# Four graph layers in one program: the last layer norm computed in rows, and the sigmoid as a chain of three activations on one engine

## The chip, the cores and the metric

The kernel runs on one core of one Trainium2 chip. It is one program in which five engines work side by side, each through its own list of instructions in order, and wait for each other by semaphores: TensorE (PE, matmuls and transposes, writing to eight PSUM banks), VectorE (DVE), ScalarE (ACT, one function per instruction), GpSimd (POOL, which here issues the indirect gathers and scatters) and SyncE (SP, which issues the plain transfers). The metric is the device time of one execution in microseconds; a comparison takes the median of several.

## The reference

The input is `x` (100,000 nodes x 64 features) and 25,000 edges `src -> dst`, sorted by `dst`. Four layers follow, each added to its input and normalized over the 64 features:

```
x = layernorm(x + GCN2(x))                      # two graph convolutions, relu between
x = layernorm(x + CGCNN(x, edge_attr))          # gate = sigmoid(filter) * softplus(core), summed per dst,
                                                # two batch norms, softplus
x = layernorm(x + relu(batchnorm((x + agg) @ W + b)))
x = layernorm(x + sigmoid(GCN2w(x)))            # two weighted graph convolutions
layernorm(v) = (v - mean(v)) / sqrt(var(v) + 1e-5)
```

Only the 25,000 edges' endpoints differ from what a node can compute from itself. So each layer has a node part (all 100,000 nodes, as if they had no edges) and an edge part (25,000 rows, one per edge), and at the end the edge part's last row per destination overwrites the node's.

## The kernel before

**Layout.** A chunk of nodes (or a block of edges) is 1000 rows. It is kept turned: 128 partitions hold two times 64 features, 500 columns hold the rows. There are 100 chunks of nodes and 25 blocks of edges. `J` (128x128) averages over each 64 partitions in a matmul, and `C` = identity minus `J` subtracts that average. A fp32 matmul shows as two instructions in the trace, so four of them are "x8".

**A layer norm, turned** is: matmul with `C` (step `y`), square on ScalarE (`sq`), matmul with `J` (`var`), Ln and Exp with scale -0.5 on ScalarE (`lnv`, `rstd`), product on VectorE (`out`). The result has to be put in rows before it can be stored to `out` (100,000 x 64): `rows_of` makes four transposes (`row`), `rows_evac` copies the bank to `rows_out` on ScalarE (`evrow`), and SP stores it.

**A sigmoid** is made of Exp and Ln, which are in one table: VectorE makes -|z| (`neg_abs`, step `nabs`), ScalarE takes Exp and Ln(1 + .) (`sigmoid_log`, `lsig`), VectorE makes min(z, 0) - that (`sigmoid_arg`, `arg`), ScalarE takes Exp (`sigmoid_end`, `sig`).

**Stages.** The program is a row of stages, each over its chunks or blocks with four slots of buffers and of two PSUM banks: node0, e0, e1, e2, e3, e4, node1e, node1, e5, e6, e6s, node2 (first 32 chunks), e7, node2 (68 chunks, "second part"), e8. Between two stages every engine waits for all steps and transfers of the stage before (`all_done`).

**node2** takes four chunks as a group, and each engine goes over the four slots u = 0..3 step by step (`in_groups_ahead`). In one group i the lists are:

- TensorE: `y` x4, `var` x4, `hid` x4 (w31), `g` x4 (w32), `h` of group i+1 x4, `y2` x4, `var2` x4, 4 x 4 transposes.
- VectorE: `out` x4 (L1755), `relu0` x4 (L2036), then per slot `z` (adds a bias, L2039) and -|z| (L1666), `arg` x4 (L1672), `add` x4 (L1755), `vec` of group i+1 x4 (L1755), `out2` x4.
- ScalarE: `sq` x4, Ln and Exp x4, Exp and Ln of the sigmoid x4 (L1267, L1269), relu of group i+1 x4 (L1432), last Exp of the sigmoid x4 (L1274), `sq2` x4 (L1236), Ln and Exp x4 (L1242, L1244), evacuation x4 (L1259).
- SP: loads of group i+1, stores of group i.

POOL meanwhile gathers 200 tiles of 125 rows for the edge stage that comes next (L813): those for e7 during the first part, those for e8 during the second.

**e3** takes block by block (`in_turn`: at turn k an engine does its steps for blocks k, k-1, k-2). VectorE per block: `arg` (L1672) of the block before, two tensor_scalars (L1887, L1889), -|z| (L1666), max(.,0)+log (L1900), product (L1755), a segmented sum in two halves of 64 partitions (scan L1750 and copy L1752, twice), mask (L1905), statistics (L1907). ScalarE makes softplus and sigmoid with six activations. The loads bring 2 x 256 KB, the store takes 256 KB.

**e8** is likewise in turns and does the last layer norm for edges; POOL waits for `evrow` of block n and issues 8 scatters of 125 rows each into `out` (L843), 200 in all. ScalarE's evacuation waits until the scatters of block n-4 have landed (`scattered`).

## Time and profile before

| | us |
|---|---|
| median of 3 runs (lowest to highest) | 4933.49 (4924.43 to 4940.98) |
| the profiled execution's own time | 4937.33 |
| its span on the core | 4935.5 |

| engine | busy us | share | instructions |
|---|---|---|---|
| TensorE matmuls | 2947.7 | 60% | 8404 |
| GpSimd | 2574.5 | 52% | 2014 |
| VectorE | 2280.2 | 46% | 3482 |
| ScalarE | 2134.4 | 43% | 3511 |

No engine is busy for most of the span, since the stages differ in what limits them. A share of the whole says little here; each stage has to be read by itself, from its windows, from the chain of waits in it and from the timelines of its engines. The granted clock is given as a share of full speed: 1.0 is 2.4 GHz, 0.5 is 1.2 GHz. The stages that the change touches are e3 (about 2083 to 2297 us from the span's start), node2's first part (3390 to 3708), e7 between its parts (3708 to 3944), its second part (3944 to 4588) and e8 (4588 to 4935).

### The profile page before, as it was taken

Reading aid. Unit: us, or ns where it says so; the run is one execution under the profiler, and the core shown is the slowest. Engines: PE = TensorE matmul, PEld = TensorE weight load, DVE = VectorE, ACT = ScalarE, POOL = GpSimd, SP = SyncE. Lnnn points to the kernel's source line nnn. Section 1 sums busy time; section 2 is a strip of 40 time slices with the busy share of each in tenths; the row PEclk is TensorE's granted clock in tenths of the full one; section 3 lists DMA queues with packets and bytes.
Section 4 is the critical chain, followed back from the end, with each engine's and each line's share of the span. In section 5 each row is a group of like instructions: output and inputs, shape, how many; then the busy total and the mean of one; then the engine's idle time right before and its main releaser. Section 6 shows DMA issues by size and latency. Waiting matters only on the chain.

```text
span 4935.5 us, 35675 instructions
## 1 busy us (share of the span) xinstructions
PE 2947.7 (60%) x8404; PEld 1352.3 (27%) x8404; DVE 2280.2 (46%) x3482; ACT 2134.4 (43%) x3511; POOL 2574.5 (52%) x2014
## 2 busy tenths in 40 slices
PE   4999004455534546502568886678776487887562
PEld 1222002233322323200222222244333333333331
DVE  2333003333323333398446668534557655555661
ACT  2665001122111211245788882466761176676431
POOL 4777778888658778600018830004880088400387
PEclk9999555777765567755779996689896699899555
DMA  4554202222223344323534443542226422111221
GB/s 123 129 129 117 42 9 46 63 62 56 57 69 88 78 104 99 102 87 123 170 101 126 124 125 102 173 129 74 56 52 171 153 61 59 53 58 51 68 69 24
DMA packets 335387, 442.20 MB, mean 90 GB/s; under 512 B 126413, under 2 KB 272622, under 8 KB 334925
## 3 DMA queue, kind: packets, MB, share of 16 engines
q1 hardware_dynamic: 245578, 410.94, 27.7%
q0 software_dynamic: 89600, 28.96, 5.5%
q8 instruction: 72, 1.18, 0.1%
q14 instruction: 137, 1.12, 0.1%
HBM read 255.80 MB, written 213.45 MB: 95 GB/s over the span
## 4 chain that ended last, share of the span: by engine, by line
PE 17%; DVE 13%; ACT 10%; issue 8%; POOL 5%; DMA 4%; SPq 1%; POOLq 0%; DVEq 0%; ACTq 0%
PE bank L879 16%; POOL out L843 5%; DVE bufs L1750 3%; ACT bufs L1242 3%; ACT bufs L1244 2%; DVE bufs L1755 2%; DVE bufs L2039 1%; ACT bufs L1384 1%; DMA bufs<-rows 1%; ACT bufs L1432 1%; DMA tab<-rows_out 1%; ACT bufs L1386 1%; DVE bufs L2036 1%; PE bank L869 1%; DVE bufs L1672 1%
## 5 line engine op out<-in xcount | busy, mean ns | idle before, releaser
L813 POOL DMA_INDIRECT ring<-tab,idx_slot x1000 | 1316.7, 1317 | 1616.6 <-issue 597.0
L879 PE MATMUL bank<-bufs,mats 128*128 128x500 f32 (+1 forms) x1650 | 724.6, 657 | 201.3 <-DVE bufs L1755 66.1
L879 PE MATMUL bank<-bufs,C 128*128 128x500 f32 x900 | 624.8, 839 | 326.6 <-DVE bufs L1755 325.6
L1236 ACT ACTIVATE bufs<-bank,cols 128x500 f32<-128x500 f32 x300 | 200.6, 675 | 778.0 <-PE bank L892 504.9
L1660 DVE SCALAR_TENSOR_TENSOR bufs<-bank,cols,bufs 128x500 f32<-128x500 f32 x300 | 221.5, 738 | 670.8 <-ACT bufs L1244 670.8
L879 PE MATMUL bank<-bufs,J 128*128 128x500 f32 x950 | 479.5, 639 | 65.0 <-ACT bufs L1236 47.8
L1242 ACT ACTIVATE bufs<-bank,cols 128x500 f32<-128x500 f32 x575 | 384.4, 669 | 185.9 <-PE bank L879 170.7
L843 POOL DMA_INDIRECT out<-rows_out,idx_last x200 | 242.3, 1211 | 422.2 <-issue 422.2
L879 PEld LDWEIGHTS bank<-bufs,mats 128*128 128x128 f32 (+1 forms) x1650 | 249.8, 201 | 555.5 <-issue 353.3
L879 PEld LDWEIGHTS bank<-bufs,C 128*128 128x128 f32 x900 | 215.3, 265 | 635.5 <-issue 558.7
L1755 DVE TENSOR_TENSOR bufs<-bufs 128x500 f32<-128x500 f32 x500 | 325.6, 678 | 122.0 <-ACT bufs L1274 50.9
L862 PE MATMUL bank<-ident,ring 125*128 125x125 f32 x600 | 138.1, 376 | 397.4 <-issue 221.1
L1244 ACT ACTIVATE bufs<-bufs 128x500 f32<-128x500 f32 x575 | 356.2, 619 | 18.3
L1750 DVE TENSOR_TENSOR_SCAN bufs<-same_raw,carry,bank 64x500 f32<-64x500 bf16 x200 | 250.3, 1251 | 115.4 <-PE bank L862 109.4
L1755 DVE TENSOR_TENSOR bufs<-bank,bufs 128x500 f32<-128x500 f32 x200 | 135.8, 679 | 359.1 <-ACT bufs L1244 359.1
L799 POOL DMA_INDIRECT slots<-slot_stats,idx_last x200 | 238.1, 1190 | 121.2 <-issue 121.2
L805 POOL DMA_INDIRECT src_info<-slots,idx_src x200 | 255.4, 1277 | 74.9 <-issue 71.9
L813 POOL DMA_INDIRECT ring<-in_x,idx_src x200 | 259.2, 1296 | 61.0 <-issue 61.0
L813 POOL DMA_INDIRECT rows<-in_x,idx_dst x200 | 259.2, 1296 | 61.0 <-issue 61.0
L879 PEld LDWEIGHTS bank<-bufs,J 128*128 128x128 f32 x950 | 182.4, 203 | 343.6 <-issue 305.2
L869 PE MATMUL bank<-ident,bufs 128*125 128x128 f32 x1100 | 205.6, 315 | 95.1 <-DVE bufs L1755 40.5
L1236 ACT ACTIVATE bufs<-bank 128x500 f32<-128x500 f32 x275 | 161.4, 587 | 202.9 <-PE bank L879 202.0
(209 smaller groups left out, 4146.3 us busy)
## 6 DMA issues: line engine op xcount, KB each, us to landing
x<-bufs SPq DMA_DIRECT2D x250, 250.0 KB
bufs<-x SPq DMA_DIRECT2D x250, 250.0 KB
tab<-rows_out SPq DMA_DIRECT2D x125, 250.0 KB
bufs<-in_xt SPq DMA_DIRECT2D x100, 250.0 KB
out<-rows_out SPq DMA_DIRECT2D x100, 250.0 KB
ring<-tab,idx_slot POOLq DMA_INDIRECT x1000, 3.1
rows<-own SPq DMA_DIRECT2D x50, 250.0 KB
ring<-xr SPq DMA_DIRECT2D x50, 250.0 KB
```

Of the source, the lines that this page charges most:

```text
L799: po.indirect_dma_start(SLOTS, bass.IndirectOffsetOnAxis(ap=idx_last[:, c:c + 1], axis=0), slot_rows[:, c, :], None, bounds_check=NODES - ...
L805: po.indirect_dma_start(src_info[:, c, :], None, SLOTS, bass.IndirectOffsetOnAxis(ap=idx_src[:, c:c + 1], axis=0), bounds_check=NODES - 1, ...
L813: po.indirect_dma_start(dst[:, place(t), :], None, source, bass.IndirectOffsetOnAxis(ap=index(t), axis=0), bounds_check=bound, oob_is_err= ...
L843: po.indirect_dma_start(out, bass.IndirectOffsetOnAxis(ap=idx_last[:, c:c + 1], axis=0), rows_out[:, u, place(t), :], None, bounds_check=N ...
L869: last = nc.tensor.transpose(dst[0:TILE, 128 * j:128 * j + 128], value[:, TILE * j:TILE * j + TILE], ident[:, :])
L879: return mm(dst, w, v, start=True, stop=True)
L1236: act(P.B[buf][:, u, :], at_bank(P, u, k), ACT.Square, bias=bias).then_inc(P.s(sq), 1)
L1242: act(P.B[buf][:, u, :], at_bank(P, u, k), ACT.Ln, bias=K["eps"]).then_inc(P.s(lnv), 1)
L1244: act(P.B[buf][:, u, :], P.B[buf][:, u, :], ACT.Exp, scale=-0.5).then_inc(P.s(name), 1)
L1660: ins = v.scalar_tensor_tensor(out=P.B[out][:, u, :], in0=at_bank(P, u, ky), scalar=bias, in1=P.B[rs][:, u, :], op0=ALU.add, op1=ALU.mult)
L1750: part(2 * h + 1, v.tensor_tensor_scan(out=out[lo, :], data0=keep[lo, :], data1=msg[lo, :], initial=carry[lo, 0:1], op0=ALU.mult, op1=ALU. ...
L1755: return v.tensor_tensor(out, a, b, op)
```

## The change

1. **The last layer norm (node2, e8) is computed in rows.** `centred_rows` takes the sum in its turned form as the weights and `C` as the moving data: four matmuls give (v - mean) with rows on 125 partitions, eight rows of 64 features each, in one bank. ScalarE squares it from the bank into `scaled` (125x512), VectorE sums over 64 (`TENSOR_REDUCE`, 125x8), ScalarE takes Ln and Exp of the 125x8 sums, and VectorE multiplies the bank by that, spread over 64, into `rows_out`. `y2`, `var2`, the transposes, the full-width Ln and Exp, `out2` turned and the evacuation are gone. SP and POOL wait for `out2`; in e8 the wait for landed scatters moves from ScalarE to VectorE. TensorE's `y` of the next group now waits for `out2` of this one, because both use bank 1 of the slot.
2. **The sigmoid** is exp(-ln(1 + exp(-z))), three activations in a row on ScalarE. So that exp stays finite, z is held at -40 or above: in node2 by the `z` instruction (its second operation is a max), in e8 by a Relu of z + 40 on ScalarE (`pos`). `neg_abs` and `sigmoid_arg` are gone.
3. **e3 likewise:** both arguments are held by Relu on ScalarE (now seven activations), VectorE loses `arg`, one tensor_scalar and -|z|, and max(.,0)+log becomes max(z, log). Three 128x1 instructions are added ahead of the stage.

```diff
+            def centred_rows(P, u, k, buf):
+                for j in range(4):
+                    last = one(bank[8 // P.slots * u + k][0:TILE, 128 * j:128 * j + 128],
+                               P.B[buf][:, u, TILE * j:TILE * j + TILE], C[:, :])
+                return last
...
-                        P.free(pe, "evrow", i, u)
+                        P.free(pe, "out2", i, u)
                         P.wait(pe, "vec", P.at(i, u))
                         one(at_bank(P, u, 1), C[:, :], P.B["b"][:, u, :]).then_inc(P.s("y"), 1)
...
-                        if more:
-                            P.wait(pe, "act", P.at(i + 1, u))
                         P.wait(pe, "add", P.at(i, u))
-                        one(at_bank(P, u, 0), C[:, :], P.B["o0"][:, u, :]).then_inc(P.s("y2"), 1)
-                    for u in us:
-                        variance(P, i, u, 1, "sq2", "var2", "lnv2", "g")
-                    for u in us:
-                        rows_of(P, i, u, 0, "o1", "out2")
+                        centred_rows(P, u, 1, "o0").then_inc(P.s("row"), 1)
...
-            in_turn(pe, P_e8, [(0, tr), (2, y), (2, var), (3, rows)])
+            in_turn(pe, P_e8, [(0, tr), (2, rows)])
...
+            def sigmoid(P, i, u, buf, bias=0.0):
+                n = P.at(i, u)
+                act(P.B[buf][:, u, :], P.B[buf][:, u, :], ACT.Exp, scale=-1.0, bias=bias).then_inc(P.s("lsig"), 1)
                 P.wait(ac, "lsig", n, 1)
+                act(P.B[buf][:, u, :], P.B[buf][:, u, :], ACT.Ln, bias=1.0).then_inc(P.s("lsig"), 1)
+                P.wait(ac, "lsig", n, 2)
+                act(P.B[buf][:, u, :], P.B[buf][:, u, :], ACT.Exp, scale=-1.0).then_inc(P.s("sig"), 1)
+
+            def row_square(P, i, u, k):
+                P.free(ac, "red", i, u)
+                P.wait(ac, "row", P.at(i, u))
+                act(flat_rows(scaled[:, u]), bank[8 // P.slots * u + k][0:TILE, :], ACT.Square).then_inc(P.s("sq2"), 1)
+
+            def row_root(P, i, u):
+                n = P.at(i, u)
+                P.wait(ac, "red", n)
+                act(root_rows[:, u, :], root_rows[:, u, :], ACT.Ln, scale=1.0 / D, bias=K["eps"][0:TILE]).then_inc(P.s("ln2"), 1)
+                P.wait(ac, "ln2", n)
+                act(root_rows[:, u, :], root_rows[:, u, :], ACT.Exp, scale=-0.5).then_inc(P.s("rstd2"), 1)
...
-                act(P_e3.B["b"][:, u, :], P_e3.B["in1"][:, u, :], ACT.Abs, scale=K["s1c"], bias=K["t1c"]).then_inc(P_e3.s("act"), 1)
+                act(P_e3.B["b"][:, u, :], P_e3.B["in1"][:, u, :], ACT.Relu, scale=K["n1c"], bias=K["l1c"]).then_inc(P_e3.s("act"), 1)
...
-                sigmoid_log(P_e3, i, u, P_e3.B["a"][:, u, :], P_e3.B["g2"][:, u, :])
+                act(P_e3.B["a"][:, u, :], P_e3.B["in0"][:, u, :], ACT.Relu, scale=K["s1f"], bias=K["l1f"]).then_inc(P_e3.s("pos"), 1)
+                P_e3.wait(ac, "pos", n)
+                sigmoid(P_e3, i, u, "a", K["limit"])
-            in_turn(ac, P_e3, [(1, end), (0, logs)])
+            in_turn(ac, P_e3, [(0, logs)])
...
                     for u in us:
-                        sigmoid_log(P, i, u, P.B["in1"][:, u, :], P.B["in1"][:, u, :])
+                        P.wait(ac, "z", P.at(i, u))
+                        sigmoid(P, i, u, "e")
                     if more:
                         for u in us:
                             relu(i + 1, u)
                     for u in us:
-                        sigmoid_end(P, i, u, P.B["e"][:, u, :], P.B["e"][:, u, :], "add")
-                    for u in us:
-                        square(P, i, u, 0, 0.0, "g", "y2", "sq2", "var2")
-                    for u in us:
-                        rstd(P, i, u, 1, "c", "var2", "lnv2", "rstd2", "out2")
-                    for u in us:
-                        rows_evac(P, i, u, 0)
+                        row_square(P, i, u, 1)
+                    for u in us:
+                        row_root(P, i, u)
...
-            in_turn(ac, P_e8, [(1, end), (2, sq), (2, root), (3, evrow), (0, log)])
+            in_turn(ac, P_e8, [(3, root), (1, sig), (2, sq)])
...
+            def row_sums(P, i, u):
+                P.wait(dv, "sq2", P.at(i, u))
+                v.reduce_sum(root_rows[:, u, :], scaled[:, u], mybir.AxisListType.X).then_inc(P.s("red"), 1)
+
+            def row_normal(P, i, u, k):
+                P.wait(dv, "rstd2", P.at(i, u))
+                tt(rows_out[:, u], bank_rows(P, u, k), root_rows[:, u, :].unsqueeze(2).to_broadcast([TILE, TILES, D]),
+                   ALU.mult).then_inc(P.s("out2"), 1)
...
-            in_turn(dv, P_e3, [(1, arg), (0, z), (2, sums)])
+            in_turn(dv, P_e3, [(0, z), (1, sums)])
...
+                    for u in us:
+                        row_sums(P, i, u)
                     for u in us:
-                        P.wait(dv, "rstd2", P.at(i, u))
-                        tt(P.B["o1"][:, u, :], at_bank(P, u, 0), P.B["c"][:, u, :], ALU.mult).then_inc(P.s("out2"), 1)
+                        P.stored(dv, "st", i, u)
+                        row_normal(P, i, u, 1)
...
-            in_turn(dv, P_e8, [(0, weigh), (1, arg), (2, add), (0, sums), (3, normal)])
+            in_turn(dv, P_e8, [(0, weigh), (2, add), (3, square_sums), (0, sums), (3, normal)])
```

What the change moves on the engines, at three places. A row is a line of the kernel, the operation, what it writes and reads, its size, the semaphores it waits for, and how many such follow each other.

VectorE, one group of node2 (second part), before, from `out` to `add`:

```order
L1755 TENSOR_TENSOR bufs<-bank,bufs 128x500 [waits rstd] x4
L2036 TENSOR_SCALAR bufs<-bank,cols 128x500 [waits hid] x4
L2039 TENSOR_SCALAR bufs<-bank,cols 128x500 [waits g]
L1666 SCALAR_TENSOR_TENSOR bufs<-bufs 128x500 [waits z]
L2039 TENSOR_SCALAR bufs<-bank,cols 128x500 [waits g]
L1666 SCALAR_TENSOR_TENSOR bufs<-bufs 128x500 [waits z]
L2039 TENSOR_SCALAR bufs<-bank,cols 128x500 [waits g]
L1666 SCALAR_TENSOR_TENSOR bufs<-bufs 128x500 [waits z]
L2039 TENSOR_SCALAR bufs<-bank,cols 128x500 [waits g]
L1666 SCALAR_TENSOR_TENSOR bufs<-bufs 128x500 [waits z]
L1672 SCALAR_TENSOR_TENSOR bufs<-bufs 128x500 [waits lsig] x4
L1755 TENSOR_TENSOR bufs<-bufs 128x500 [waits sig] x4
```

and now, from `out` to the first `out2`; lines are those of the changed kernel:

```order
L1754 TENSOR_TENSOR bufs<-bank,bufs 128x500 [waits row,rstd] x4
L2032 TENSOR_SCALAR bufs<-bank,cols 128x500 [waits g,hid] x4
L2035 TENSOR_SCALAR bufs<-bank,cols 128x500 [waits g] x4
L1754 TENSOR_TENSOR bufs<-bufs 128x500 [waits sig] x4
L1754 TENSOR_TENSOR bufs<-bufs 128x500 [waits act,ld0]
L1754 TENSOR_TENSOR bufs<-bufs 128x500 [waits act,ld1]
L1754 TENSOR_TENSOR bufs<-bufs 128x500 [waits act,ld2]
L1754 TENSOR_TENSOR bufs<-bufs 128x500 [waits act,ld3]
L1666 TENSOR_REDUCE root_rows<-scaled 125x8 [waits sq2] x4
L1754 TENSOR_TENSOR rows_out<-bank,root_rows 125x512 [waits rstd2,st0]
```

The four -|z| and the four `arg` are gone; between `vec` of the next group and `out2` the row sums stand.

TensorE, one group of node2 (second part), before, from `y` to the first transpose:

```order
L879 MATMUL bank<-bufs,C 128x500 [waits vec,evrow] x4
L879 MATMUL bank<-bufs,J 128x500 [waits sq,lnv] x4
L879 MATMUL bank<-bufs,mats 128x500 [waits out] x4
L879 MATMUL bank<-bufs,mats 128x500 [waits relu0] x4
L879 MATMUL bank<-bufs,mats 128x500 [waits ld0]
L879 MATMUL bank<-bufs,mats 128x500 [waits ld1]
L879 MATMUL bank<-bufs,mats 128x500 [waits ld2]
L879 MATMUL bank<-bufs,mats 128x500 [waits ld3]
L879 MATMUL bank<-bufs,C 128x500 [waits add,act] x4
L879 MATMUL bank<-bufs,J 128x500 [waits sq2,lnv2] x4
L869 MATMUL bank<-ident,bufs 125x128 [waits out2,evrow]
```

and now, from `y` to the centring of slot 0 in rows:

```order
L881 MATMUL bank<-bufs,C 128x500 [waits vec,out2] x4
L881 MATMUL bank<-bufs,J 128x500 [waits sq,lnv] x4
L881 MATMUL bank<-bufs,mats 128x500 [waits out] x4
L881 MATMUL bank<-bufs,mats 128x500 [waits relu0] x4
L881 MATMUL bank<-bufs,mats 128x500 [waits ld0]
L881 MATMUL bank<-bufs,mats 128x500 [waits ld1]
L881 MATMUL bank<-bufs,mats 128x500 [waits ld2]
L881 MATMUL bank<-bufs,mats 128x500 [waits ld3]
L881 MATMUL bank<-C,bufs 125x128 [waits add]
L881 MATMUL bank<-C,bufs 125x128 x3
```

Eight matmuls over 500 columns and sixteen transposes are replaced by sixteen matmuls over 128 columns, and they come straight after `h`.

VectorE, one block of e3 before:

```order
L1672 SCALAR_TENSOR_TENSOR bufs<-bufs 128x500 [waits lsig,sig]
L1887 TENSOR_SCALAR bufs<-bufs,cols 128x500 [waits ld0]
L1889 TENSOR_SCALAR bufs<-bufs,cols 128x500 [waits msg]
L1666 SCALAR_TENSOR_TENSOR bufs<-bufs 128x500 [waits lsig,msg]
L1900 SCALAR_TENSOR_TENSOR bufs<-bufs 128x500 [waits act,sig]
L1755 TENSOR_TENSOR bufs<-bufs 128x500 [waits vec]
L1750 SCALAR_TENSOR_TENSOR bufs<-same_raw,carry,bufs 64x500 [waits vec]
L1752 COPY carry<-bufs 64x1 [waits scan]
L1750 SCALAR_TENSOR_TENSOR bufs<-same_raw,carry,bufs 64x500 [waits scan]
L1752 COPY carry<-bufs 64x1 [waits scan]
L1905 SCALAR_TENSOR_TENSOR bufs<-same_raw,bufs 128x500 [waits st2,scan]
L1907 BN_STATS stats_u<-bufs 128x6 [waits out]
```

and now:

```order
L1889 TENSOR_SCALAR bufs<-bufs,cols 128x500 [waits ld3]
L1754 TENSOR_TENSOR bufs<-bufs 128x500 [waits act,msg]
L1754 TENSOR_TENSOR bufs<-bufs 128x500 [waits sig,vec]
L1749 SCALAR_TENSOR_TENSOR bufs<-same_raw,carry,bufs 64x500 [waits vec]
L1751 COPY carry<-bufs 64x1 [waits scan]
L1749 SCALAR_TENSOR_TENSOR bufs<-same_raw,carry,bufs 64x500 [waits scan]
L1751 COPY carry<-bufs 64x1 [waits scan]
L1900 SCALAR_TENSOR_TENSOR bufs<-same_raw,bufs 128x500 [waits st2,scan]
L1902 BN_STATS stats_u<-bufs 128x6 [waits out]
```

Twelve instructions a block have become nine.

## Rows read from the trace of the kernel before

**Rows 1.** Windows by stage: stretch, length, busy (instructions), clock, DMA share, GB/s.
```profile
2083.00:2297.00 214.00, 0.56 (x2) 0.50 (x2) 197.39 (x320) 94.03 (x156) 0.00 (x0) 0.51 0.29 91
2305.00:2430.00 125.00, 77.96 (x200) 35.70 (x200) 70.06 (x100) 104.90 (x175) 0.00 (x0) 0.75 0.65 191
3944.00:4588.00 644.00, 510.46 (x1224) 226.56 (x1224) 349.18 (x544) 443.94 (x748) 263.51 (x200) 0.91 0.20 56
4588.00:4935.00 347.00, 174.86 (x400) 85.86 (x400) 163.71 (x250) 105.00 (x175) 242.28 (x200) 0.51 0.24 56
```

**Rows 2.** Timeline (start, length, operation, count), second part of node2, VectorE.
```profile
4260.85 0.73 DVE L2039 TENSOR_SCALAR bufs<-bank,cols 128x500 f32<-128x500 f32 x1
...
4270.99 4.93 DVE L1755 TENSOR_TENSOR bufs<-bufs 128x500 f32<-128x500 f32 x8 [2.20 <-ACT bufs L1274]
...
4284.41 0.68 DVE L1755 TENSOR_TENSOR bufs<-bank,bufs 128x500 f32<-128x500 f32 x1 [0.54 <-ACT bufs L1244]
...
4298.39 0.73 DVE L2039 TENSOR_SCALAR bufs<-bank,cols 128x500 f32<-128x500 f32 x1
```

**Rows 3.** Timeline of the same group, ScalarE.
```profile
4262.39 0.62 ACT L1267 ACTIVATE bufs<-bufs 128x500 f32<-128x500 f32 x1 [4.75 <-DVE bufs L1666]
4263.04 0.62 ACT L1269 ACTIVATE bufs<-bufs 128x500 f32<-128x500 f32 x1
...
4267.65 2.73 ACT L1432 ACTIVATE bufs<-bank,cols 128x500 f32<-128x500 f32 x4
4270.27 2.15 ACT L1274 ACTIVATE bufs<-bufs 128x500 f32<-128x500 f32 x4
```

**Rows 4.** Timeline of the same group, TensorE.
```profile
4271.82 6.64 PE L879 MATMUL bank<-bufs,C 128*128 128x500 f32 x8 [5.60 <-DVE bufs L1755]
...
4285.74 3.52 PE L879 MATMUL bank<-bufs,C 128*128 128x500 f32 x8
4289.10 3.52 PE L879 MATMUL bank<-bufs,J 128*128 128x500 f32 x8
```

**Rows 5.** Timeline: first group, last group, last evacuation of the second part.
```profile
3963.38 0.73 DVE L2039 TENSOR_SCALAR bufs<-bank,cols 128x500 f32<-128x500 f32 x1
...
4561.21 0.73 DVE L2039 TENSOR_SCALAR bufs<-bank,cols 128x500 f32<-128x500 f32 x1
...
4583.47 0.60 ACT L1259 ACTIVATE rows_out<-bank 125x512 f32<-125x512 f32 x1 [0.17 <-PE bank L869]
```

**Rows 6.** Timeline of e3, VectorE, one block and the next one's start.
```profile
2189.51 0.66 DVE L1672 SCALAR_TENSOR_TENSOR bufs<-bufs 128x500 f32<-128x500 f32 x1
2190.08 0.54 DVE L1887 TENSOR_SCALAR bufs<-bufs,cols 128x500 f32<-128x500 f32 x1
...
2191.23 0.68 DVE L1666 SCALAR_TENSOR_TENSOR bufs<-bufs 128x500 f32<-128x500 f32 x1
2191.83 0.67 DVE L1900 SCALAR_TENSOR_TENSOR bufs<-bufs 128x500 f32<-128x500 f32 x1
...
2197.51 0.66 DVE L1672 SCALAR_TENSOR_TENSOR bufs<-bufs 128x500 f32<-128x500 f32 x1
```

**Rows 7.** Groups by form, a timeline row of e6s, a page group: nearest rows for new work.
```profile
L1750 DVE TENSOR_TENSOR_SCAN bufs<-same_raw,carry,bank 64x500 f32<-64x500 bf16 x200 | 250.3, 1251 | 115.4 <-PE bank L862 109.4 <-DMA bufs<-x2d 2.3
...
L1579 DVE TENSOR_REDUCE viol<-same_raw 100x1 f32<-100x250 f32 x1 | 0.4, 414 | 0.0
...
3293.65 3.76 PE L879 MATMUL bank<-mats,bufs 128*125 128x128 f32 x32 [0.41 <-ACT bufs L1422]
...
L813 POOL DMA_INDIRECT ring<-tab,idx_slot x1000 | 1316.7, 1317 | 1616.6 <-issue 597.0
```

**Rows 8.** Timeline of e8: first normalized block, first and last scatter.
```profile
4626.09 0.67 DVE L1658 TENSOR_TENSOR bufs<-bank,bufs 128x500 f32<-128x500 f32 x1
...
4629.73 1.24 POOL L843 DMA_INDIRECT out<-rows_out,idx_last  x1 [361.56 <-issue]
...
4931.43 1.19 POOL L843 DMA_INDIRECT out<-rows_out,idx_last  x1 [0.30 <-issue]
```

118 lines of the change are left out of this document (46 added, 72 removed).

## The prediction

> **What bounds the kernel now.** I began with the windows by stage. Their clock column and the engines' busy times show that the four stages touched have four different limits [rows 1]. In e3 VectorE is busy for 197.4 of 214 us: it is the bound, ScalarE has half the stage free. In node2's second part no engine is the bound: in 644 us TensorE is busy 510, ScalarE 444, VectorE 349. That is a loop of waits, and only the timelines of its engines say how long the loop is. In e8 POOL is busy for 242 of 347 us; the rest is what comes before its first scatter and 0.3 us between two.
>
> Next I followed one group of node2 in the timelines, starting where VectorE does its first `z` (called 0 here; the row stands at 4260.85) [rows 2]. z(0) to z(0) of the next group is 37.54 us, and over 17 groups of the second part it is (4561.21 - 3963.38)/16 = 37.36 [rows 5]. The loop falls into two parts: from z(0) to the first `y` matmul of the next group (4260.85 to 4285.74, 24.9 us) and from `y` to the next z(0) (4285.74 to 4298.39, 12.65 us) [rows 2, 4]. The first part is the sigmoid and the last layer norm, which the change rebuilds; the second is left as it is. The first part holds a second thing: TensorE idles 5.6 us before `y2`, and then takes 6.64 us for four matmuls that take 3.52 us a little later, as at 1.2 against 2.4 GHz [rows 4]. So 3.1 us of the 24.9 are clock.
>
> **e3.** VectorE's block starts at 2189.51 and the next at 2197.51: 8.00 us, all back to back. The change takes out `arg` (to 2190.08: 0.57), one of two tensor_scalars (2190.08 to 2191.23 is both: 0.57 each) and -|z| (to 2191.83: 0.60) [rows 6]. That is 1.75, and max+log keeps its length as a plain max. The new block is 6.25 us. ScalarE now has seven activations in a chain instead of six. A dependent one starts 0.65 after its forerunner (4262.39 to 4263.04) [rows 3]; with scale or bias from a column I give 0.8 to four of them: about 5.1, at the most 7 x 0.8 = 5.6, so it stays under 6.25 and is hidden; were the cover gone, every us over 6.25 would cost 25. Transfers must now bring 768 KB in 6.25 us, 123 GB/s, where another stage moved 191 GB/s [rows 1]. Nothing else is late. The first product has to wait for one chain of 5 us, which is about what the two turns of lead cost before; three 128x1 instructions add 0.6. So 25 x 1.75 = 43.8, less nothing that I can see: **-43.8 us**.
>
> **node2, the part from z(0) to `y`.** Times from z(0):
> - z of slot 0 ends at 0.75 and ScalarE starts the chain of slot 0 at 0.8. Exp, Ln, Exp: 0.65 + 0.65, and 0.52 to the next slot's first (the step between independent activations, from 2.15 for four) [rows 3]. That is 1.82 a slot, 7.3 for four, to 8.05. The round over VectorE and back (5.45 of -|z|, then `arg`) is gone, but so is the overlap: twelve activations run where eight did before the relu.
> - relu of the next group x4: 2.62 (4267.65 to 4270.27) [rows 3], to 10.7. Meanwhile VectorE adds, the last at 8.2 to 8.9, and TensorE centres in rows. The nearest row is 32 matmuls of 128 columns for four slots in 3.76 us, 0.94 a slot [rows 7], 1.9 at the slow clock. The last is ready at 9.9 to 10.9, before ScalarE asks for it at 12.2. It is hidden by the relu; with that cover gone it would cost about 2 us a group.
> - squares x4 on ScalarE at 0.52: 10.7 to 12.8, the first done at 11.3. VectorE has finished `vec` (4th starts at 10.8) and starts the first row sum at 11.4.
> - row sums x4. The trace has no reduction over an inner 64. The nearest is one of 250 elements, 0.414 us [rows 7], 1.6 ns an element, which makes 0.69 for 512, like VectorE's other full-width operations (0.68), whose step is 0.61 (4.93 for eight) [rows 2]. From above, the scan takes 1.25 for 500 [rows 7]. I take 0.6, since the reduction's own row is nearer: to 13.8.
> - the roots on 125x8 instead of 128x500. At full width two dependent activations are 1.3 [rows 3], the first ready at 14.1, and `y` 0.3 later; below nothing is excluded, since it is work in the loop. For 8 columns I take 0.5, ready at 13.3 behind the squares.
> - the product, 0.68 as at 4284.41 [rows 2]: VectorE 13.8 to 14.5. It also waits for the stores of the group before, issued some 30 us earlier. `y` starts at **14.65**.
>
> So the part shrinks from 24.9 to 14.65. But the clock's 3.1 us doesn't vanish. TensorE is now idle from about 10 to 14.65, after a thin stretch of centring matmuls, and the first thing behind the gap is `y`. In place of `y2`, `y` will be slow. What I count is (24.9 - 3.1) - 14.65 = 7.1 us, rounded to 7.0 a group. 16 intervals here and 7 in the first part make 23: **-161 us**, period 30.4.
>
> The last group of each part has no relu behind it. Before, z(0) to the end of the last evacuation is 4561.21 to 4584.07, 22.9 us [rows 5]. Now: sigmoids to 8.15, add 8.9, centring 10 to 11, square, sum, root, product 2.6 more: 13.1. Twice -9.8: **-19.6 us**.
>
> SP is passed only once: its stores now wait for `out2`, which lies 0.5 to 1 us ahead of where the copies would have ended, and its loads stay behind the stores with some 15 us until `h` asks for them.
>
> **What the shorter first part uncovers.** POOL gathers for e7 beside it: 200 of 1.32 us [rows 7] with 0.3 between, some 320 us, which before were as long as the part (318 us). Now some 55 us of them fall into e7. e7 asks for block k only 8 to 9 us after block k-1, and starts with 20 blocks ready, so it never waits for POOL. But some 35 gathers of 32 KB, 1.1 MB, share its transfers: nothing at the least, 5.9 us at 191 GB/s [rows 1]. I take **+2**.
>
> **e8.** Scatters run from 4629.73 to 4931.43 without a wait [rows 8]; POOL keeps its pace, so only the first one's start counts. The first product on VectorE stood at 4626.09; four turns of weigh, transposes and scans come before it, each now without -|z| (0.6), while `arg` stood beside the transposes and the new row sum nearly so: about 2.8 earlier with the steps between. Then four transposes (some 1.2 at the slow clock) and an evacuation of 0.6 [rows 5] lay between that product and the first scatter: 1.9 less. **-4.7 us**. Above it VectorE waits in `out2` for landed scatters and holds the scans queued behind it. A turn is below 8 us and POOL's block is 12, so POOL doesn't notice.
> By the Trainium skill (GPSIMD Engine Reference, Specifications) GpSimd shares its SBUF interface with VectorE, and instructions with two SBUF inputs contend with it. The change takes two of these out of every block of e8. The first scatter took 1.24 and the last 1.19 [rows 8]; were all of that contention, the page would make the sum some 4 us better. I leave it out.
>
> **Sum.** -43.8 - 161 - 19.6 + 2 - 4.7 = -227.1. The profiled execution took 4937.3, 4 above the median of 4933.5; it becomes 4710, and I leave the 4 within the rounding: **4710 us**, 4.6% faster. About 0.3% is what a measurement of this kernel can tell from no change.
>
> **Rivals.**
> (a) *The gap doesn't slow TensorE.* `y` then runs as at 4285.74, and 23 x 3.1 = 71 us more are gained: 4639. For it: centring matmuls fill part of what was an empty gap. Against: 5.6 us of idling slowed the matmuls behind it, and 4.7 is not much less [rows 4]. 6%.
> (b) *The row sum goes as the scan does*, 1.25 instead of 0.6: four of them before the first product, +2.6 a group, 60 us, and 3 for the ends: 4773. For it: 64 elements at a time is a shape that no row has. Against: the row of 0.414. 6%. The Trainium skill (VectorE: DVE Perf Modes, Rules for kernel authors) calls tensor_reduce the slowest operation of that engine and advises against it in a hot path. It sides with (b); the reduction's row here doesn't, being no slower than other fp32 operations an element.
> (c) *Slower than before: TensorE stays at 1.2 GHz through all of node2.* e8 shows this: clock 0.51 with TensorE busy for 175 of 347 us in small pieces, against 0.91 in node2 [rows 1]. A group would need 20 matmuls of 1.66 = 33 us, 7.5 for centring, and 2.2 from the last centring to `y`: 43, +5.6 over 37.4, 129 us for 23. With e3, the ends, e7 and e8 (-66) that is +63: 5000. It decides when the clock costs 12.9 us a group or more (37.4 + 66/23 = 40.3, less 27.4 without any slow matmul). Against: `var`, `hid`, `g` and `h` still follow each other closely for some 15 us, as they do before at full clock. 3%.
> (d) *A wait that I don't see* gives back up to half of node2's gain, e.g. `y` bound to the product, or loads behind late stores: up to 4790. 7%. The same chance covers the change doing in e3 less than it says, with ScalarE as the new bound.
>
> **Chances.** Forecast 78%; (a) 6, (b) 6, (c) 3, (d) 7. The forecast's own range comes from the clock: the slow stretch may cost 1.9 to 5 a group instead of 3.1 (-28 to +44), and the root 7 in all. So 4682 to 4755. The range reaches to (b): 4680 to 4773. It leaves out (a), (c) and part of (d). Faster by over 0.3%: 96%; within: 1%; slower: 3%.
>
> **What would show it.** In e3 VectorE's block at 6.25 us with ScalarE idling. In node2 z(0) to z(0) at 30.4; `y` of 6.6 us behind a gap of some 4.7; the row sum at 0.6 a step; the first product 14 us behind z(0). POOL's first scatter 32 us after e8 begins instead of 37. e7 no longer than 240 us. It is wrong if the period is above 32 or TensorE's clock in node2 falls below 0.8.

## The result and the profile after

| | before | changed |
|---|---|---|
| median of the runs, us | 4933.56 (4924.43 to 4940.98) | 4694.42 (4681.75 to 4701.84) |
| ratio, 95% interval | 1 | 0.9516 (0.9500 to 0.9532) |
| span of the profiled execution, us | 4935.5 | 4692.5 |

The forecast was 4710 us. A second series of the changed kernel (below) gave the same ratio.

The stages as windows of the changed kernel (columns as in [rows 1]: stretch, length, busy us and instructions of each engine, granted clock, DMA share, GB/s): e3, node2's second part, e8.

```profile
2091.00:2250.00 159.00, 0.00 (x0) 0.00 (x0) 148.91 (x226) 118.61 (x175) 0.00 (x0) 0.50 0.34 107
3842.00:4352.00 510.00, 410.20 (x1224) 202.87 (x1224) 306.95 (x476) 349.89 (x680) 263.84 (x200) 0.90 0.26 71
4352.00:4692.00 340.00, 89.34 (x400) 82.08 (x400) 148.39 (x225) 89.15 (x175) 239.52 (x200) 0.53 0.24 57
```

Against [rows 1], node2's part is 134 us shorter at nearly the same clock (0.90 against 0.91), and e3 is still VectorE's. One block of e3 on VectorE, from one tensor_scalar to the next, answers to [rows 6]:

```profile
2101.05 0.52 DVE L1889 TENSOR_SCALAR bufs<-bufs,cols 128x500 f32<-128x500 f32 x1
2101.61 1.39 DVE L1754 TENSOR_TENSOR bufs<-bufs 128x500 f32<-128x500 f32 x2
2103.03 1.25 DVE L1749 TENSOR_TENSOR_SCAN bufs<-same_raw,carry,bufs 64x500 f32<-64x500 bf16 x1
...
2107.29 0.53 DVE L1889 TENSOR_SCALAR bufs<-bufs,cols 128x500 f32<-128x500 f32 x1
```

The block is 6.24 us, with no idle time: ScalarE's chain of seven activations is hidden.

One group of node2's second part, VectorE first (columns: start, length, engine, line, operation, out<-in, count, and idle time before with its releaser). It answers to [rows 2]; L2035 is `z`, L1666 the row sum, and the last of the L1754 rows is the product into `rows_out`:

```profile
4158.41 2.79 DVE L2035 TENSOR_SCALAR bufs<-bank,cols 128x500 f32<-128x500 f32 x4
...
4169.87 2.46 DVE L1666 TENSOR_REDUCE root_rows<-scaled 125x8 f32<-125x512 f32 x4
4172.24 2.47 DVE L1754 TENSOR_TENSOR rows_out<-bank,root_rows 125x512 f32<-125x512 f32 x4
...
4187.18 2.79 DVE L2035 TENSOR_SCALAR bufs<-bank,cols 128x500 f32<-128x500 f32 x4
```

ScalarE in the same group: the relu of the next group, the squares, and the root of slot 0:

```profile
4166.44 2.73 ACT L1436 ACTIVATE bufs<-bank,cols 128x500 f32<-128x500 f32 x4
4169.05 2.07 ACT L1271 ACTIVATE scaled<-bank 125x512 f32<-125x512 f32 x4
4170.96 0.35 ACT L1277 ACTIVATE root_rows<-root_rows,cols 125x8 f32<-125x8 f32 x1
4171.34 0.21 ACT L1279 ACTIVATE root_rows<-root_rows 125x8 f32<-125x8 f32 x1
```

TensorE in this group and at the `y` of the next one, which answers to [rows 4]: centring in rows (`bank<-C,bufs`), then `y` (`bank<-bufs,C`) and `var` (`bank<-bufs,J`):

```profile
4163.61 3.02 PE L881 MATMUL bank<-C,bufs 128*125 128x128 f32 x24
4167.30 1.14 PE L881 MATMUL bank<-C,bufs 128*125 128x128 f32 x8 [0.67 <-DVE bufs L1754]
4172.98 5.07 PE L881 MATMUL bank<-bufs,C 128*128 128x500 f32 x8 [4.54 <-DVE rows_out L1754]
4177.89 3.52 PE L881 MATMUL bank<-bufs,J 128*128 128x500 f32 x8
...
4201.75 6.04 PE L881 MATMUL bank<-bufs,C 128*128 128x500 f32 x8 [4.54 <-DVE rows_out L1754]
...
4231.49 6.53 PE L881 MATMUL bank<-bufs,C 128*128 128x500 f32 x8 [4.54 <-DVE rows_out L1754]
```

The gap ahead of `y` is 4.54 us in every group, released by VectorE's first product, and `y` behind it takes 5.07, 6.04 and 6.53 us in turn instead of 3.52. The windows of the gap, of these three `y` and of what follows the first show the granted clock (the number behind POOL's):

```profile
4168.44:4172.98 4.54, 0.00 (x0) 0.00 (x1) 4.54 (x9) 4.34 (x14) 0.00 (x0) 0.95 0.01 2
4172.98:4178.05 5.07, 5.07 (x9) 2.43 (x10) 1.74 (x3) 1.76 (x3) 0.00 (x0) 0.71 0.33 87
4178.05:4187.00 8.95, 8.67 (x21) 3.23 (x20) 5.04 (x8) 5.44 (x9) 0.00 (x0) 1.00 0.54 181
4201.75:4207.80 6.05, 6.05 (x9) 2.74 (x10) 1.74 (x3) 1.76 (x3) 0.00 (x0) 0.59 0.40 122
4231.50:4238.00 6.50, 6.50 (x9) 2.84 (x10) 1.73 (x3) 1.76 (x3) 0.00 (x0) 0.55 0.44 133
```

The clock is at its lower level (1.2 GHz) for a part of `y` that differs from group to group, and back at 2.4 GHz behind it.

VectorE's `z` in the first and the last group of the second part, and the two clearings of `carry` at which e7 begins and ends:

```profile
3596.83 0.06 DVE L1801 MEMSET carry<- 128x1 f32 x1 [11.20 <-DMA out<-rows_out]
3841.61 0.06 DVE L1801 MEMSET carry<- 128x1 f32 x1 [16.71 <-DMA own<-scaled]
...
3862.16 2.02 DVE L2035 TENSOR_SCALAR bufs<-bank,cols 128x500 f32<-128x500 f32 x3
...
4335.89 1.38 DVE L2035 TENSOR_SCALAR bufs<-bank,cols 128x500 f32<-128x500 f32 x2
```

So the mean period is (4335.89 - 3862.16)/16 = 29.61 us, against 37.36 [rows 5].

Where the 243 us between the two spans went, stretch by stretch (the ends of node2's parts run from the last group's z(0) to the last copy or product, e8 from VectorE's first weighing):

| stretch | before | after | difference | forecast |
|---|---|---|---|---|
| up to e3 | 2093.70 | 2091.06 | -2.6 | 0 |
| e3, from its clearing of `carry` to its last aggregate | 205.71 | 161.30 | -44.4 | -43.8 |
| on to node2's first z(0) | 1114.6 | 1112.1 | -2.4 | 0 |
| 7 + 16 intervals of node2 | 857.6 | 681.0 | -176.6 | -161 |
| ends of its two parts | 45.7 | 27.7 | -18.1 | -19.6 |
| e7 | 234.2 | 244.8 | +10.6 | +2 |
| e7 to z(0) | 21.4 | 20.6 | -0.8 | 0 |
| e8, to the last scatter | 338.5 | 330.1 | -8.4 | -4.7 |

### The profile page after: what moved, and what is told of

It reads as the page before. It is cut to its first block, busy times and chain, and to the rows that moved or that the text cites. A ratio compares the mean times of both kernels' runs of the same rounds, so it can differ in the third digit from the quotient of the medians.

```text
span 4692.5 us, 34461 instructions
## 1 busy us (share of the span) xinstructions
PE 2701.6 (58%) x8404; PEld 1307.1 (28%) x8404; DVE 2159.6 (46%) x3286; ACT 2006.2 (43%) x3436; POOL 2572.2 (55%) x2014
## 3 DMA queue, kind: packets, MB, share of 16 engines
q1 hardware_dynamic: 245578, 410.94, 28.8%
## 4 chain that ended last, share of the span: by engine, by line
PE 14%; DVE 14%; ACT 12%; issue 5%; POOL 5%; DMA 4%; SPq 1%; POOLq 0%; DVEq 0%; ACTq 0%
PE bank L881 13%; POOL out L845 5%; DVE bufs L1749 4%; DVE bufs L1754 3%; ACT bufs L1238 3%; ACT bufs L1240 2%; DMA bufs<-rows 2%; ACT bufs L1263 1%; ACT bufs L1265 1%; ACT bufs L1388 1%; ACT bufs L1261 1%; DVE bufs L2032 1%; DVE root_rows L1666 1%; ACT bufs L1390 1%; DMA tab<-rows_out 1%
## 5 line engine op out<-in xcount | busy, mean ns | idle before, releaser
L881 PE MATMUL bank<-bufs,C 128*128 128x500 f32 x650 | 467.0, 863 | 269.8 <-DVE bufs L1754 164.3
L1232 ACT ACTIVATE bufs<-bank,cols 128x500 f32<-128x500 f32 x300 | 200.3, 675 | 783.3 <-PE bank L894 504.8
L1754 DVE TENSOR_TENSOR bufs<-bufs 128x500 f32<-128x500 f32 x525 | 355.8, 681 | 158.7 <-ACT bufs L1265 87.0
L845 POOL DMA_INDIRECT out<-rows_out,idx_last x200 | 239.5, 1198 | 283.2 <-DMA bufs<-x3d 222.6
L881 PE MATMUL bank<-bufs,J 128*128 128x500 f32 x700 | 337.6, 617 | 43.6 <-ACT bufs L1232 26.4
L1238 ACT ACTIVATE bufs<-bank,cols 128x500 f32<-128x500 f32 x450 | 301.0, 669 | 119.9 <-PE bank L881 104.7
L881 PEld LDWEIGHTS bank<-bufs,C 128*128 128x128 f32 x650 | 160.5, 276 | 512.5 <-issue 359.3
L1240 ACT ACTIVATE bufs<-bufs 128x500 f32<-128x500 f32 x450 | 278.7, 619 | 14.3
L864 PEld LDWEIGHTS bank<-ident,ring 125*128 125x128 f32 x600 | 100.0, 198 | 571.7 <-issue 550.8
L864 PE MATMUL bank<-ident,scaled 125*128 125x125 f32 x100 | 27.3, 428 | 323.5 <-DVE rows_out L1754 323.5
L881 PEld LDWEIGHTS bank<-bufs,J 128*128 128x128 f32 x700 | 130.0, 196 | 233.7 <-issue 203.9
L881 PEld LDWEIGHTS bank<-mats,bufs 128*125 128x125 f32 x1200 | 157.9, 209 | 92.7 <-issue 63.7
```

What stands on the lines that cost most here:

```text
L845: po.indirect_dma_start(out, bass.IndirectOffsetOnAxis(ap=idx_last[:, c:c + 1], axis=0), rows_out[:, u, place(t), :], None, bounds_check=N ...
L864: last = nc.tensor.transpose(dst[:, TILE * j:TILE * j + TILE], rows[:, 128 * j:128 * j + 128], ident[0:TILE, 0:TILE])
L881: return mm(dst, w, v, start=True, stop=True)
L1232: act(P.B[buf][:, u, :], at_bank(P, u, k), ACT.Square, bias=bias).then_inc(P.s(sq), 1)
L1238: act(P.B[buf][:, u, :], at_bank(P, u, k), ACT.Ln, bias=K["eps"]).then_inc(P.s(lnv), 1)
L1240: act(P.B[buf][:, u, :], P.B[buf][:, u, :], ACT.Exp, scale=-0.5).then_inc(P.s(name), 1)
```

## The experiments

The question is which part of the change is worth what, whether the gap ahead of `y` is what slows it, and what lengthens e7.

**1. The sigmoid alone in node2, on the kernel before.** e3, e8 and the last layer norm stay as before.

```diff
-                        sigmoid_log(P, i, u, P.B["in1"][:, u, :], P.B["in1"][:, u, :])
+                        P.wait(ac, "z", P.at(i, u))
+                        sigmoid(P, i, u, "e")
...
-                        sigmoid_end(P, i, u, P.B["e"][:, u, :], P.B["e"][:, u, :], "add")
...
-                        own(P, "z", P.at(i, u), v.tensor_scalar(P.B["e"][:, u, :], at_bank(P, u, 1), K["b32"], None, ALU.add))
-                        neg_abs(P, i, u, P.B["in1"][:, u, :], P.B["e"][:, u, :])
+                        v.tensor_scalar(P.B["e"][:, u, :], at_bank(P, u, 1), K["b32"], -LIMIT, ALU.add, ALU.max)\
+                         .then_inc(P.s("z"), 1)
```

> The kernel before with only node2's sigmoid replaced by the chain of three activations (e3, e8 and the turned layer norm as before). Theory (the loop of waits from z to y sets the time): the adds end earlier, but y2 of slot 0 still waits for the relu of the next group, at 8.8 us behind z(0) instead of 11.0; period 37.4 to about 35.2, z(0) to y 24.9 to 22.8; 23 x 2.1 = 49 us, time about 4885. Rival (node2's gain comes from the layer norm alone, the sigmoid's round over VectorE was hidden): period 37.4, time 4934. A second rival: TensorE's shorter idle time also gives the clock back, 3 us more a group, time about 4815.

Measured: 4841.99 us (4834 to 4848), ratio 0.9819 (0.9797 to 0.9841), 88 us less than the kernel before. That is more than the theory and less than the second rival: the period is 34.09 instead of 37.36, 75 us in 23 intervals, and the ends of the two parts are some 9 us shorter. TensorE there:

```profile
4162.96 11.30 PE L880 MATMUL bank<-bufs,mats 128*128 128x500 f32 x24
4177.73 5.32 PE L880 MATMUL bank<-bufs,C 128*128 128x500 f32 x8 [3.46 <-ACT bufs L1442]
```

The gap ahead of `y2` has shrunk from 5.60 to 3.46 us, and `y2` takes 5.32 instead of 6.64. 1.3 us of the 3.3 that a group lost are therefore the slow matmuls.

**2. The last layer norm in rows alone in node2.** The sigmoid, e3 and e8 stay as before.

```diff
-                        one(at_bank(P, u, 0), C[:, :], P.B["o0"][:, u, :]).then_inc(P.s("y2"), 1)
-                    for u in us:
-                        variance(P, i, u, 1, "sq2", "var2", "lnv2", "g")
-                    for u in us:
-                        rows_of(P, i, u, 0, "o1", "out2")
+                        centred_rows(P, u, 1, "o0").then_inc(P.s("row"), 1)
...
-                        square(P, i, u, 0, 0.0, "g", "y2", "sq2", "var2")
-                    for u in us:
-                        rstd(P, i, u, 1, "c", "var2", "lnv2", "rstd2", "out2")
-                    for u in us:
-                        rows_evac(P, i, u, 0)
+                        row_square(P, i, u, 1)
+                    for u in us:
+                        row_root(P, i, u)
```

> The kernel before with only node2's last layer norm in rows (e3, e8 and the sigmoid as before). Theory: last add at 12.6 us behind z(0), row sums behind vec from 15.1, first product ends at 18.2, y at 18.3; with a slow y of 2 to 3 us the period is about 33.5 to 34; 23 x 3.6 plus 10 for the ends is about 95 us, time about 4840. With e1 that makes 49 + 95 = 144 of the 195 that the change brought in node2 and its ends, so the two parts together bring some 50 us more than one by one. Rival (parts add up, nothing is shared): e1 and e2 together bring 195, time of this one about 4790. Rival (slow centring matmuls, 1.9 us a slot, come on the path here): y at about 20, time about 4880.

Measured: 4810.84 us (4799 to 4829), ratio 0.9753 (0.9730 to 0.9775), 119 us less. Periods of 30.75 and 34.1 come mixed, mean (4454.31 - 3929.49)/16 = 32.80. The two kinds of group on TensorE:

```profile
4143.43 5.13 PE L880 MATMUL bank<-C,bufs 128*125 128x128 f32 x32 [5.44 <-DVE bufs L1779]
4150.63 3.62 PE L880 MATMUL bank<-bufs,C 128*128 128x500 f32 x8 [2.06 <-DVE rows_out L1779]
...
4174.25 6.75 PE L880 MATMUL bank<-C,bufs 128*125 128x128 f32 x32 [5.51 <-DVE bufs L1779]
4183.07 5.32 PE L880 MATMUL bank<-bufs,C 128*128 128x500 f32 x8 [2.06 <-DVE rows_out L1779]
```

Behind a gap of 5.4 to 5.5 us the centring matmuls come either at 5.13 us with a `y` of 3.62, or at 6.75 with a `y` of 5.32. 1.6 + 1.7 is the difference between the two periods, so the clock makes up all of it. The time lies between the theory (4840) and the first rival (4790).

The two edits give 3.3 and 4.6 us a group alone and 7.75 together. In the periods as measured the gains add up, and the theory that the two together bring some 50 us more than one by one is out.

**3. e3's part alone.** The edit is the e3 part of the diff above: ScalarE's chain of seven activations, the plain max on VectorE, and three 128x1 instructions.

> The kernel before with only the stage e3 changed. Theory: VectorE bounds e3, its block goes from 8.00 to 6.25 us, the stage loses 44 us and nothing else moves: 4889. Rival (part of the 44 is lost again or comes from elsewhere, as the 5.5 us that the changed kernel was faster outside the stages it touches): 4889 plus or minus 5, and e2 or e4 differ from the kernel before. A gain below 35 would speak for transfers or ScalarE as the new bound.

Measured: 4893.26 us (4889.7 to 4898.7), ratio 0.9926 (0.9906 to 0.9945), 37 us less, and in the second series (experiment 12) 4894.77. Within e3 all 44.5 us are there: 161.25 us from the clearing to the aggregate. e7 gives some back, of which more below.

**4. The row sums of node2 twice.** An additional sum into a spare tile, whose result nothing reads, ahead of each; the rest is the changed kernel.

```diff
+                v.reduce_sum(spare_rows[:, u, :], scaled[:, u], mybir.AxisListType.X)
                 v.reduce_sum(root_rows[:, u, :], scaled[:, u], mybir.AxisListType.X).then_inc(P.s("red"), 1)
```

> The changed kernel, with each row sum of node2 done twice (the first result is not used). Theory (y of the next group waits for the first product, which stands behind four row sums on VectorE): z(0) to y goes from 14.6 to 17.0, 4 x 0.6 a group; 23 groups plus the two ends make 58 us, time about 4752. Rival (y is bound by something else, e.g. vec or ScalarE, and the row sums are covered): no change, 4694. In between: the clock of the slow y takes up a part, since its costs varied from 1.5 to 2.5 us a group.

Measured: 4753.02 us (4740 to 4760), ratio 0.9635 (0.9612 to 0.9658), 58 us more than the changed kernel and as the theory had it (4752). The period is (4395.48 - 3886.39)/16 = 31.82, +2.21 for four sums of 0.6. The sums are on the path: `y` waits for the first product, queued behind all of them.

```profile
4152.90 1.14 PE L882 MATMUL bank<-C,bufs 128*125 128x128 f32 x8 [0.68 <-DVE bufs L1757]
4160.94 5.63 PE L882 MATMUL bank<-bufs,C 128*128 128x500 f32 x8 [6.91 <-DVE rows_out L1757]
```

Note the slow matmuls: behind 6.91 us of idling `y` takes 5.63, 5.14 and 6.59 us in turn, no more than behind 4.54. A longer gap doesn't cost in proportion. The windows of this gap and of the `y` behind it show why:

```profile
4154.05:4160.94 6.89, 0.00 (x0) 0.00 (x0) 6.89 (x13) 4.70 (x14) 5.54 (x4) 0.80 0.06 5
4160.94:4166.57 5.63, 5.62 (x9) 2.58 (x10) 1.74 (x3) 1.76 (x3) 4.60 (x4) 0.64 0.34 90
```

The clock fell well before the gap was over: 0.80 in it, 0.73 and 0.69 in the next two, against 0.95, 0.79 and 0.90 in three gaps of 4.54 us of the changed kernel. The part of the slow stretch that falls into the gap costs nothing.

**5. The changed kernel again**, as the companion of the next three.

> The changed kernel itself, beside the next three on the same chip. All theories: 4694 within 0.3%. It says how much of a difference of 5 to 10 us between the next ones can be trusted, and whether e7 lasts 245 us again (234 in the kernel before).

Measured: 4694.81 us (4689.8 to 4700.5), ratio 0.9516 (0.9500 to 0.9532), e7 244.1 us.

**6. 40 chunks instead of 32 in node2's first part**, so that POOL's gathers for e7 end beside it.

```diff
-NODE2_EARLY = 32
+NODE2_EARLY = 40
```

> The changed kernel with 40 chunks of node2 ahead of e7 instead of 32 (60 behind instead of 68; same work in all). Theory (e7 is 10.6 us longer because POOL's gathers, which the shorter first part no longer covers, fall into it and share its transfers): the first part lasts 59 us longer, the gathers end with it, e7 is back at 234 to 236 and the time is 9 us less, 4685. Rival (e7 is longer for another reason, e.g. how its loads line up): e7 stays at 243 to 246, time 4694.

Measured: 4695.46 us (4686.9 to 4696.1), ratio 0.9512 (0.9496 to 0.9528): no difference. One gather is left in e7 instead of 38, and e7 takes 242.4 us, not 234.

**7. Filler matmuls ahead of `y`.** Behind the centring of a group TensorE multiplies `C` with 500 columns of weights, once a slot (four matmuls, x8 in the trace), into the bank that the relu of the next group has just left. Nothing reads them.

```diff
+                    if more:
+                        for u in us:
+                            P.wait(pe, "act", P.at(i + 1, u))
+                            for _ in range(1):
+                                one(at_bank(P, u, 0), C[:, :], filler)
```

> The changed kernel; in node2 TensorE makes, behind the centring matmuls, one matmul of 500 columns per slot whose result nobody reads (it waits for the next group's relu of that slot). Theory (y is slow only because TensorE idled 4.5 us ahead of it): the idle time shrinks to some 1.3 us, y takes 3.5 us instead of 5.1 to 6.0, the period is 27.3 instead of 29.6; 23 x 2.3 = 53 us, time about 4641. Rival (the clock falls already in the thin stretch of centring matmuls, and the four extra ones run at 1.66 each): they end at about 17.5 behind z(0), y begins 3 us later, period 31 to 33, time about 4750.

Measured: 4639.38 us (4633.5 to 4642.4), ratio 0.9400 (0.9385 to 0.9416), 55 us less than the changed kernel. The period is 27.32 in all 23 intervals, where the changed kernel went through 28.8, 29.7 and 30.2.

```profile
4156.25 1.14 PE L881 MATMUL bank<-C,bufs 128*125 128x128 f32 x8 [0.67 <-DVE bufs L1761]
4157.22 3.52 PE L881 MATMUL bank<-mats,C 128*128 128x500 f32 x8
4161.93 3.62 PE L881 MATMUL bank<-bufs,C 128*128 128x500 f32 x8 [1.19 <-DVE rows_out L1761]
```

From the first group of the second part to the last the granted clock never falls:

```profile
3864.00:4284.00 420.00, 387.54 (x1223) 189.50 (x1222) 275.95 (x429) 314.34 (x611) 231.46 (x178) 1.00 0.29 80
```

`y` starts no earlier and takes 3.62 us. Four matmuls that compute nothing of use shorten a group by 2.3 us: the gap was what slowed `y`.

**8. Filler and 40 chunks.**

> e7 with 40 chunks ahead of e7 as in e6. If both theories hold the gains add up, nearly: with a period of 27.3 ten groups last 273 + 20 us, a little less than POOL's 316 us of gathers, so a few of them still fall into e7: 4632 to 4636. If only the clock theory holds: 4641.

Measured: 4636.65 us (4633.4 to 4638.4), ratio 0.9398 (0.9382 to 0.9414): 2.7 us less than with the filler alone, which its intervals don't tell from nothing. e7 takes 241.0 us with 13 gathers inside, against 247.2 with 47.

**9. The kernel before, profiled again.**

> The kernel before, unchanged, profiled a second time, for stage e7 alone. It took 234.2 us in the profile of before (3707.86 to 3942.03, from one clearing of `carry` to the next), but 244.8 and 244.1 in two profiles of the changed kernel, 242.3 with the sigmoid alone and with the rows alone, and 246.5 with e3 alone, where no gather of POOL falls into e7 at all. Theory: e7 is bound by its loads and differs from execution to execution, and the 234.2 was a short one: this profile shows 240 to 247. Rival: e7 takes 234 to 236 again, so that it is the edits, through something other than the gathers, that lengthen it by 8 us or more.

Measured: e7 takes 233.8 us (one execution, 4929.22 us), so the rival is right as far as it says that 234 is not a chance of one execution. That the edits lengthen e7 is not shown by it.

```profile
3698.32 0.06 DVE L1802 MEMSET carry<- 128x1 f32 x1 [11.96 <-DMA out<-rows_out]
3932.16 0.06 DVE L1802 MEMSET carry<- 128x1 f32 x1 [16.99 <-DMA own<-scaled]
```

**10. Filler, 40 chunks, and the end of a group turned round by slot**: slot 1 is squared ahead of the root of slot 0, and summed ahead of the product of slot 0. VectorE's part of the edit is shown; ScalarE's list is turned round in the same way.

```diff
-                    for u in us:
-                        row_sums(P, i, u)
-                    for u in us:
-                        P.stored(dv, "st", i, u)
-                        row_normal(P, i, u, 1)
+                    for k in range(len(us) + 1):
+                        if k < len(us):
+                            row_sums(P, i, k)
+                        if k:
+                            P.stored(dv, "st", i, k - 1)
+                            row_normal(P, i, k - 1, 1)
```

> The changed kernel with the filler matmuls, 40 chunks in the first part of node2, and the end of a group turned round by slot: ScalarE squares slot 1 before it takes the root of slot 0, and VectorE sums slot 1 before it multiplies slot 0, and so on. The filler products are not used; the rest is computed in full. The kernel without the new order took 4636.65 us at a period of 27.32 us in node2, 14.3 of it from z(0) to y. Theory: there the four sums and four products of VectorE stand in a row (4.9 us) and y waits for the first product behind all four sums; turned round, the first product comes behind two sums, y starts 1.1 us earlier and so does everything behind it: 23 intervals by 1.1 = 25, about 4611. Rival: TensorE's other work or ScalarE takes over, since y of slot 1 to 3 still waits for its own product at 1.2 us a slot and the square behind y for all of them: then under 0.4 us a group, 4628 or more, or nothing.

Measured: 4631.62 us (4628.55 to 4633.81), ratio 0.9397 (0.9374 to 0.9421). The period is 27.01, only 0.31 less.

```profile
4171.62 3.52 PE L881 MATMUL bank<-mats,C 128*128 128x500 f32 x8
4175.32 4.32 PE L881 MATMUL bank<-bufs,C 128*128 128x500 f32 x8 [0.17 <-DVE rows_out L1762]
```

`y` does start 1.0 us earlier after z(0) (13.56 instead of 14.57), but its four slots now wait for the products one by one and take 4.32 us. 0.7 of 1.0 is given back, as the rival said. The ratio is the lowest of all, and no different from that of experiments 7 and 8.

**11. The filler alone, on the kernel before**, ahead of `y2`.

```diff
                             h(i + 1, u)
+                        for u in us:
+                            P.wait(pe, "act", P.at(i + 1, u))
+                            one(at_bank(P, u, 0), C[:, :], filler)
```

> The kernel before with the filler alone: one matmul of 500 columns by each of the 2 halves a slot, 8 in a group (3.5 us), behind `h` of the next group and ahead of y2, whose bank they write before y2 does; nothing reads them. In before y2 took 6.64 us behind an idle gap of 5.60, against 3.52 for the same 8 matmuls without one. Theory: the gap alone makes y2 slow, so 3.1 us a group go, less up to 0.3 for fillers that reach into y2's start: period 37.4 to 34.3 to 34.5, 23 intervals by 2.8 to 3.1 = 64 to 71, about 4866 (4855 to 4872). The filler then gives the kernel before 65 us and the changed one 55, so the change itself is worth 225 to 232 us rather than 239 once TensorE is kept busy. Rival: the slow matmuls come from y2 standing behind fine-grained work rather than from the gap, or ScalarE and VectorE set the pace of y2's followers: under 1 us a group, 4910 or more.

Measured: 4877.07 us (4871.24 to 4881.86), ratio 0.9894 (0.9867 to 0.9920), 53 us less and some 10 short of the theory. The mean period is 34.84; three groups in four have 34.5 and the fourth 36.2 to 36.3.

```profile
4087.03 3.62 PE L879 MATMUL bank<-mats,C 128*128 128x500 f32 x8 [2.29 <-ACT bufs L1437]
4090.49 3.52 PE L879 MATMUL bank<-bufs,C 128*128 128x500 f32 x8
...
4121.60 5.32 PE L879 MATMUL bank<-mats,C 128*128 128x500 f32 x8 [2.30 <-ACT bufs L1437]
4126.75 3.52 PE L879 MATMUL bank<-bufs,C 128*128 128x500 f32 x8
```

2.3 us of idling are left ahead of the filler. In the fourth group the filler itself is slow, and `y2`, queued behind it, starts 1.7 us later. The filler takes 53 us from the kernel before and 55 from the changed one, so between the two filled kernels the change is worth 238 us, as without the filler (239), and not the 225 to 232 expected.

With these periods the slow matmuls can be taken out of experiments 1 and 2 too, as an estimate: 34.5 for the kernel before (the groups whose filler ran fast), 34.1 - 1.8 = 32.3 with the sigmoid alone, 30.75 with the rows alone (the fast groups), 27.3 with both. That is 2.2 and 3.8 alone and 7.2 together. So the waits alone do favour having both, by some 1.2 us a group, and the clock's share hid it in the periods as measured.

**12. e3's part alone again**, for e7.

> The kernel with e3's part alone a second time, for stage e7. Its first profile had e7 at 246.5 us (3657.08 to 3903.57), with node2 as in before and no gather of POOL inside e7; before has 234.2 and 233.8 in two profiles and 233.9 with filler matmuls in node2. Theory: e7 has more than one pace and an execution falls into one or the other, so that this profile may show 234 to 240 and the time moves towards 4889 (-44 us of e3 alone). Rival: the length belongs to the kernel, as two profiles of before and two of the changed kernel suggest (244.8 and 244.1): 245 to 248 again and 4893 again, and then something of e3's edit lengthens e7, 1250 us later, by 12 us, which neither gathers nor node2 explain.

Measured: 4894.77 us (4891.28 to 4896.97), ratio 0.9926 (0.9909 to 0.9943).

```profile
3659.64 0.06 DVE L1812 MEMSET carry<- 128x1 f32 x1 [12.58 <-DMA out<-rows_out]
3899.40 0.06 DVE L1812 MEMSET carry<- 128x1 f32 x1 [17.25 <-DMA own<-scaled]
```

e7 takes 239.8 us here and took 246.5 in the first profile: 6.7 us between two executions of one kernel. The two ran on different chips, so this may be the chip as well as the execution.

## Why the prediction held, and where it did not

**e3** (-43.8 forecast): -44.4 in the changed kernel and -44.5 in both profiles of the part alone. The block is 6.24 us where 6.25 was worked out.

**node2, z(0) to `y`** (14.65 us forecast): 14.57 (4158.41 to 4172.98). The steps came as worked out: row sums start at 11.46 (11.4) and cost 0.6 each, the first product stands at 13.83 (13.8). The root on 125x8 is hidden behind the squares and sums: its first two activations take 0.35 and 0.21 us. Experiment 4 confirms what waits for what. Rival (d), a wait not seen, did not come.

The Trainium skill (VectorE: DVE Perf Modes, Rules for kernel authors) speaks for a dear row sum. This trace doesn't agree for this shape: 678 ns a sum over 125 of them, like the 0.68 of the multiplications at 125x512.

```profile
L1666 DVE TENSOR_REDUCE root_rows<-scaled 125x8 f32<-125x512 f32 x125 | 78.6, 678 | 0.3
```

Rival (b) is out.

**The clock** (3.1 us a group forecast, as before): the mechanism was right, the size was off. A gap ahead of `y` does slow it (experiment 7, and rival (a) is out), but by 1.5, 2.5 and 3.0 us in turn, on average 2.3, as the period falls from 29.61 to 27.32 with the filler. This is the term that makes the period 29.61 instead of 30.4, and with it -176.6 instead of -161. It was read from one row, 6.64 us behind 5.60 [rows 4], and carried over whole; the kernel before has a `y2` of 5.25 us (at 3974.25) at the start of the second part, behind 5.50, and reaches 6.6 only some groups later. The prediction's own range (1.9 to 5) holds the 2.3. Rival (c) is out too: the clock of the part stayed at 0.90.

**The ends** (-19.6): -18.1. Both are 13.83 us instead of 13.1: the square of slot 3 waits until 4346.02 for its centring matmuls.

**e7** (+2 for the gathers that fall into it): +10.6 between the two profiles, and 244.8 us where the prediction wanted no more than 240. This is the step that failed: it had the stage untouched but for its transfers shared with the gathers. The gathers explain some 2 us of it by experiment 6, as forecast; the other 8 had no term. The 38 that fall into e7 moved 0.33 MB there by the records of their queue, not the 1.1 MB of the prediction. Time of e7 and gathers that start inside it:

| kernel | e7, us | gathers inside |
|---|---|---|
| before, again, with filler | 234.2, 233.8, 233.9 | 0, 0, about 10 |
| e3 alone, again | 246.5, 239.8 | 0, 0 |
| sigmoid alone, rows alone | 242.3, 242.3 | 17, 21 |
| changed, again | 244.8, 244.1 | 38, 38 |
| 40 chunks | 242.4 | 1 |
| sums twice | 245.0 | 25 |
| filler; with 40 chunks; turned round | 247.2, 241.0, 237.8 | 47, 13, about 20 |

With none inside e7 was anything from 233.8 to 246.5, and taking 37 of 38 away gave 2 us. What e7 waits for is its loads, `bufs<-rows`, in pieces of 11 to 12.5 us on the chain of waits, in all of these kernels. The pace of the blocks bound by them is 9.0 us in before (27.0 for three) and 9.4 to 9.8 in the first profile of e3 alone. One kernel gave 246.5 and 239.8 (experiment 12). That before, before again and before with filler all gave 234, and every other kernel 238 to 247, is not explained; what settles a kernel into the one pace or the other stays open.

A rival that no run tests is the chip. Experiments 1 to 4 ran on one (242.3 to 246.5), 5 to 8 on a second (241.0 to 247.2), 9 to 11 on a third (233.8, 237.8, 233.9) and 12 on a fourth (239.8), and no chip is on record for the first two profiles, so kernel and chip are mixed in this table. Against the chip as the whole cause stand the medians, each against the kernel before in the same series: e3 alone gains 37 and 35 us where its stage gains 44.5, and the changed kernel 240 where e3, node2 and e8 gain 247. So 7 to 10 us are lost outside the changed stages in three series; they fit e7, but medians don't say in which stage they are lost.

**e8** (-4.7): -8.4. The first scatter comes 31.15 us after VectorE's first weighing (4358.38 to 4389.53), as the 32 that the prediction asked for; before it was 36.84, so -5.7 instead of -4.7. The missing us is on VectorE: the first product came 3.8 us earlier (33.2 to 29.4 behind the first weighing) and not 2.8, and from it to the scatter the 1.9 are as forecast. Another -2.7 lie in the scatters themselves, the mean of which fell from 1211 to 1198 ns:

```profile
L845 POOL DMA_INDIRECT out<-rows_out,idx_last x200 | 239.5, 1198 | 283.2 <-DMA bufs<-x3d 222.6 <-issue 60.0 <-DVE rows_out L1754 0.6
```

The Trainium skill (GPSIMD Engine Reference, Specifications) speaks for contention of VectorE's operations with two SBUF inputs with GpSimd. The traces agree, and show where it sits. One scatter beside the sum `add`, in the kernel before, and one beside -|z|, in the kernel of experiment 1, whose e8 is that of before:

```profile
4677.14 0.67 DVE L1755 TENSOR_TENSOR bufs<-bufs 128x500 f32<-128x500 f32 x1
4677.26 1.62 POOL L843 DMA_INDIRECT out<-rows_out,idx_last  x1 [0.30 <-issue]
...
4639.50 0.68 DVE L1675 SCALAR_TENSOR_TENSOR bufs<-bufs 128x500 f32<-128x500 f32 x1
4639.70 1.54 POOL L844 DMA_INDIRECT out<-rows_out,idx_last  x1 [0.30 <-issue]
```

A scatter that starts while such an operation is under way is longer, the more of the operation is left: 1.62 us when it starts 0.11 into it, 1.42 at 0.32, about 1.19 from 0.54 on. In the kernel before 14 of the 200 start so and hold all 4.4 us above 1.19 a scatter; the other 186, of which 58 start beside a scan or an operation with an input from PSUM, take 1.19 to 1.24. In the changed kernel 21 start so, but mostly late in the operation, and hold 1.5 us. So the -2.7 are contention. But none of the 14 starts beside -|z| or `arg`: it was `add`, which stays, that held them. The two operations that went can only have acted through the rhythm of the block, which decides where the starts fall; that the gain lies near the 4 us which the prediction worked out, and left out, is partly chance.

**The sum.** The clock (-16 us), e8 (-4) and the two untouched stretches (-5) went one way, the ends (+1.5) and e7 (+9) the other: -243 instead of -227. The error of 16 us is what is left of some 26 one way and 10 the other, so the total is nearer than its parts. Stages ahead of e3, which no edit touches, ended at 2093.70 and 2084.26 us in two profiles of the kernel before, so some 9 us of any difference between two executions here are no effect of a change.

## What to carry to other kernels

In a loop of waits follow one iteration from engine to engine and price each step from rows of the same shape; here that gave 14.65 us for what then took 14.57. A gap on TensorE has a price of its own in the first matmuls behind it, so when an edit removes the slow matmuls, look for where the next gap stands, and read the granted clock there; filling it with matmuls that need nothing is cheap and was worth 55 us. A stage bound by transfers can change its pace by 4% between kernels that leave it alone: take its spread from several profiles, on one chip and on others, before putting a difference down to an edit.

## What the runs showed that was not expected

- The slow matmuls don't follow the length of the gap: four matmuls of 500 columns (x8; 3.52 us otherwise) took 6.64 behind 5.60 us of idling (before), 5.32 behind 3.46 (sigmoid alone), 5.07, 6.04 and 6.53 behind 4.54 (changed), 5.63, 5.14 and 6.59 behind 6.91 (sums twice), 3.62 or 5.32 behind 2.06, with thin centring ahead (rows alone), and 3.62 behind 1.19.
- Once no gap above 1.2 us was left ahead of `y`, a loop whose period had jumped between 28.8 and 30.2 us ran at 27.32 in every group, at a granted clock of 1.00 throughout.
- Activations on 125x8 take 0.21 to 0.35 us, against 0.62 to 0.68 on 128x500: most of a small one is not its data.
- A scatter issued by GpSimd was lengthened by up to 0.44 us when it started inside a VectorE operation with two SBUF inputs, and by nothing beside one with an input from PSUM.
